# A layer kernel's attention score stacks: how the bf16 pieces are paired, laid out in DRAM and loaded

### What does this kernel compute?

```python
q = heads(x @ Wq.T)
k = heads(x @ Wk.T)
qb = q.reshape(B, H, nb, bs, dk)                    # bs = 128, dk = 8
zpad = jnp.zeros((B, H, bs, dk), dtype=x.dtype)
kp = jnp.concatenate([zpad, k], axis=2).reshape(B, H, nb + 1, bs, dk)
kw = jnp.concatenate([kp[:, :, :-1], kp[:, :, 1:]], axis=3)   # this block's keys and the last block's
scores = jnp.einsum('bhnrd,bhncd->bhnrc', qb, kw) * scale
scores = jnp.where(valid[None, None], scores, jnp.finfo(scores.dtype).min)
probs = jax.nn.softmax(scores, axis=-1)
```

### What does the change do?

The products of pieces are reordered, so that the query rows of a load are pieces 0 to m-1 and the key rows pieces 3-m to 2 of a key array stored in reverse order. The products are then (0,2), (1,1), (2,0), then (0,1), (1,0), then (0,0), the same six as before, with m = 3, 2 and 1 pieces. In DRAM the three pieces of one group lie next to each other. Six loads fill a stack's pieces instead of seven. A key row is kept in SBUF as eight chunks of 512 elements (1 KB) with a gap of 8 elements behind each, and `keys_of` finds a head's keys in them. The pad row takes two loads instead of one. The stores of a piece are issued when its own cast is there. One small tile (`rs_o`) moves into `hid`.

```diff
--- before.py
+++ after.py
@@ -33,10 +33,11 @@
 KV = DK + VR
 PAIRS_Q = [(i, j) for i in range(C) for j in range(i + 1)]
 NPK, NPQ = len(PAIRS_K), len(PAIRS_Q)
-PIECE_PAIRS = [(0, 0), (0, 1), (1, 0), (1, 1), (0, 2), (2, 0)]
-Q_PIECES = [(0, 2 * DK, (0, 0)), (2 * DK, 2 * DK, (1, 1)), (4 * DK, 2 * DK, (0, 2))]
-K_PIECES = [(0, 2 * DK, (0, 1)), (2 * DK, 2 * DK, (0, 1)), (4 * DK, DK, (2,)), (5 * DK, DK, (0,))]
-SROWS = DK * len(PIECE_PAIRS)
+STACK_ROWS = [(0, 3), (3, 2), (5, 1)]
+CHUNK = 4 * W
+GAP = 8
+KC = HPH * 2 * W // CHUNK
+SROWS = DK * sum(m for _, m in STACK_ROWS)
 MROW = SROWS
 PADROW = SROWS + 3
 BIG = 1e30
@@ -77,8 +78,8 @@
             return ctx.enter_context(nc.semaphore(name))
 
 
-        q_pieces = nc.dram_tensor("q_pieces", (NB, 3, HH, B, 128, W), BF16, kind="Internal").ap()
-        k_pieces = nc.dram_tensor("k_pieces", (NB + 1, 3, HH, B, 128, 2, W), BF16, kind="Internal").ap()
+        q_pieces = nc.dram_tensor("q_pieces", (NB, HH, B, 3, 128, W), BF16, kind="Internal").ap()
+        k_pieces = nc.dram_tensor("k_pieces", (NB + 1, HH, B, 3, 128, 2, W), BF16, kind="Internal").ap()
         lane_q = nc.dram_tensor("lane_q", (B, HH, 128, W), F32, kind="Internal").ap()
         lane_k = nc.dram_tensor("lane_k", (B, HH, 128, W), F32, kind="Internal").ap()
         lane_v = nc.dram_tensor("lane_v", (B, HH, 128, W), F32, kind="Internal").ap()
@@ -127,12 +128,12 @@
         mv_c = sb("mv_c", [128, B, 2])
         lnv_c = sb("lnv_c", [128, B])
         rstd_c = sb("rstd_c", [128, B])
-        rs_o = sb("rs_o", [128, BT])
         x1 = x_in
         x2_ring = sb("x2", [128, 3, B, D])
         z_ring = sb("z", [128, 2, B, D])
         hid = sb("hid", [128, FT, BT])
         hid_c = sb("hid_c", [128, HALF, BT])
+        rs_o = hid[:, FT - 1]
 
         sqk = sb("sqk", [128, 2, HH * BT])
         conv = sb("conv", [128, 3, HH * BT])
@@ -140,7 +141,7 @@
         x_next = tok[:]
         tok_next = sqk[:, 0].rearrange("p (b d) -> p b d", b=B)
         q_stack = sb("q_stack", [128, RING, HPH, W], BF16)
-        k_stack = sb("k_stack", [128, RING, HPH, 2 * W], BF16)
+        k_stack = sb("k_stack", [128, RING, KC, CHUNK + GAP], BF16)
         v_ext = sb("v_ext", [128, B, 2, H, VE])
         mx = sb("mx", [128, NG, HPH])
         nmx = sb("nmx", [128, HPH])
@@ -293,7 +294,7 @@
 
         inner = [(i, min(128, INTER - 128 * i)) for i in range(IT)]
         N_UNITS = B * H // 2
-        STACK_DMAS = len(Q_PIECES) + len(K_PIECES) + 1
+        STACK_DMAS = 2 * len(STACK_ROWS) + 1
         x_v = a["x"].rearrange("b (n p) d -> n p b d", p=W)
         out_v = a["out"].rearrange("b (n p) d -> n p b d", p=W)
 
@@ -378,24 +379,21 @@
                 b, hh = divmod(g, HH)
                 r = slot(n, g)
                 sp.dma_start(q_stack[MROW:MROW + 3, r], a["zero_rows"]).then_inc(stacks_in[r], 16)
-                qs = q_pieces[n, :, hh, b].rearrange("p (d h) t -> p d (h t)", d=DK)
-                ks = k_pieces[n, :, hh, b].rearrange("p (d h) k t -> p d (h k t)", d=DK)
-                for into, of, pairs in ((q_stack, qs, Q_PIECES), (k_stack, ks, K_PIECES)):
-                    for row, rows, ps in pairs:
-                        if len(ps) == 1:
-                            src = of[ps[0]]
-                        elif ps[0] == ps[1]:
-                            src = of[ps[0]:ps[0] + 1].broadcast_to([2, DK, of.shape[2]])
-                        else:
-                            src = of[ps[0]:ps[1] + 1:ps[1] - ps[0]]
-                        sp.dma_start(into[row:row + rows, r].rearrange("p h t -> p (h t)"), src
-                                     ).then_inc(stacks_in[r], 16)
+                for row, m in STACK_ROWS:
+                    rows = slice(row * DK, (row + m) * DK)
+                    sp.dma_start(q_stack[rows, r].rearrange("p h t -> p (h t)"),
+                                 q_pieces[n, hh, b, 0:m].rearrange("p (d h) t -> (p d) (h t)", d=DK)
+                                 ).then_inc(stacks_in[r], 16)
+                    sp.dma_start(k_stack[rows, r, :, 0:CHUNK],
+                                 k_pieces[n, hh, b, 3 - m:3].rearrange("p (d c e) k t -> (p d) c (e k t)", d=DK, c=KC)
+                                 ).then_inc(stacks_in[r], 16)
 
             def load_pad(n, r):
 
-                sp.dma_start(k_stack[PADROW:PADROW + 1, r],
-                             a["pad_row"][:, n * W:(n + 2) * W].rearrange("a (o t) -> a o t", o=1)
-                             .broadcast_to([1, HPH, 2 * W])).then_inc(pad_in[r], 16)
+                for e in range(CHUNK // (2 * W)):
+                    sp.dma_start(k_stack[PADROW:PADROW + 1, r, :, 2 * W * e:2 * W * (e + 1)],
+                                 a["pad_row"][:, n * W:(n + 2) * W].rearrange("a (o t) -> a o t", o=1)
+                                 .broadcast_to([1, KC, 2 * W])).then_inc(pad_in[r], 16)
 
             def next_stacks(n, g):
 
@@ -406,12 +404,12 @@
 
             def pieces_to_dram(n):
 
-                sp.wait_ge(piece3, n * 2 + 2)
-                for p in range(3):
-                    sp.dma_start(q_pieces[n, p].rearrange("h b p t -> p (h b) t"),
+                for p, cast in enumerate((piece1, piece2, piece3)):
+                    sp.wait_ge(cast, n * 2 + 2)
+                    sp.dma_start(q_pieces[n, :, :, p].rearrange("h b p t -> p (h b) t"),
                                  pieces[:, 0, p, :].rearrange("p (a t) -> p a t", t=W)).then_inc(pieces_out, 16)
                     for late in range(2):
-                        sp.dma_start(k_pieces[n + late, p, :, :, :, 1 - late].rearrange("h b p t -> p (h b) t"),
+                        sp.dma_start(k_pieces[n + late, :, :, 2 - p, :, 1 - late].rearrange("h b p t -> p (h b) t"),
                                      pieces[:, 1, p, :].rearrange("p (a t) -> p a t", t=W)).then_inc(pieces_out, 16)
 
             def outputs_out(n):
@@ -486,7 +484,7 @@
 
             sp.wait_ge(zeroed, 1)
             for p in range(3):
-                sp.dma_start(k_pieces[0, p, :, :, :, 0].rearrange("h b p t -> p (h b) t"),
+                sp.dma_start(k_pieces[0, :, :, p, :, 0].rearrange("h b p t -> p (h b) t"),
                              q_stack[:, 0, 0:HH * B, :]).then_inc(pad_out, 16)
             for dst, src in plain:
                 sp.dma_start(dst, src).then_inc(weights_in, 16)
@@ -782,7 +780,7 @@
 
             def output_rstd(n):
                 act.wait_ge(oss_done, n + 1)
-                rsqrt(rs_o[:], bank[6][:, 0:BT], rs_o[:], 1, 1.0 / D).then_inc(ors_ready, 1)
+                rsqrt(rs_o, bank[6][:, 0:BT], rs_o, 1, 1.0 / D).then_inc(ors_ready, 1)
 
             def y_stats(n):
                 act.wait_ge(y_ready, n + 1)
@@ -1208,7 +1206,7 @@
                 for hh in range(HH):
                     last = dve.scalar_tensor_tensor(out=o_n[:, hh].rearrange("p b t -> p (b t)"),
                                                     in0=o_t[:, hh].rearrange("p b t -> p (b t)"), scalar=-1.0,
-                                                    in1=rs_o[:], op0=ALU.mult, op1=ALU.mult)
+                                                    in1=rs_o, op0=ALU.mult, op1=ALU.mult)
                 last.then_inc(on_ready, 1)
 
             def y_of(n):
@@ -1453,6 +1451,10 @@
                 if b == B - 1:
                     last.then_inc(qkv_done, 1)
 
+            def keys_of(r, h):
+                c, e = divmod(h, HPH // KC)
+                return k_stack[:, r, c, 2 * e * W:2 * (e + 1) * W]
+
             def scores_max(n, u):
 
                 g, v = divmod(u, UPG)
@@ -1460,9 +1462,9 @@
                 if v == 0:
                     pe.wait_ge(stacks_in[r], turns(n, g) * 16 * STACK_DMAS)
                     if n == 0 and g < RING:
-                        pe.wait_ge(pad_in[r], 16)
+                        pe.wait_ge(pad_in[r], 32)
                     elif n == 1 and g < RING:
-                        pe.wait_ge(pad_in[r], 32)
+                        pe.wait_ge(pad_in[r], 64)
                     if g == DONE_EARLY and n:
 
                         pe.wait_ge(rn_ready, n * 2)
@@ -1478,7 +1480,7 @@
                     for s in range(W // SUB):
                         last = pe.matmul(pb[s * SUB:(s + 1) * SUB, hp * SPAN:(hp + 1) * SPAN],
                                          q_stack[:, r, 2 * v + hp, s * SUB:(s + 1) * SUB],
-                                         k_stack[:, r, 2 * v + hp, s * SUB:s * SUB + SPAN],
+                                         keys_of(r, 2 * v + hp)[:, s * SUB:s * SUB + SPAN],
                                          start=False, stop=True, skip_group_check=True)
                 last.then_inc(scores1, 1)
 
@@ -1510,7 +1512,7 @@
                 for hp in range(2):
                     for kb in range(2):
                         at = (hp * 2 + kb) * W
-                        last = pe.matmul(pb[:, at:at + W], k_stack[:, r, 2 * v + hp, kb * W:(kb + 1) * W],
```

(1 more changed line is left out.)

### What does the profiler show before the change?

How to read it: one execution, slowest core, us unless ns; L and a number is a source line. 1 busy time by engine, 2 the same in 40 slices (tenths; PEclk the granted TensorE clock), 3 DMA queues, 4 the chain that set the end, 5 groups by cost and what they waited for, 6 DMA issues and landing times.

```text
span 1441.5 us, 22091 instructions
## 1 busy us (share of the span) xinstructions
PE 1096.0 (76%) x8600; PEld 737.7 (51%) x8600; DVE 939.1 (65%) x2409; ACT 511.4 (35%) x1043; POOL 170.3 (12%) x251
## 2 busy tenths in 40 slices
PE   4477778676968897788779896879779887970587
PEld 2244545353546654666447653656446645750365
DVE  3612368796887577766777577765776678668801
ACT  2033254225423543226423542336322633360121
POOL 2000000300030001200040002100040004011300
PEclk9578979888989998899979998899889998995789
DMA  9202012102210022011200131002200100020000
GB/s 294 83 22 69 20 51 74 51 23 67 66 38 23 23 81 61 13 30 67 74 29 23 31 91 49 7 30 74 73 23 22 59 26 1 15 66 0 15 8 8
DMA packets 82824, 67.70 MB, mean 47 GB/s; under 512 B 47200, under 2 KB 74016, under 8 KB 81184
## 3 DMA queue, kind: packets, MB, share of 16 engines
q1 hardware_dynamic: 76320, 60.74, 13.8%
q10 hardware_dynamic: 6400, 5.54, 1.4%
HBM read 45.55 MB, written 20.32 MB: 46 GB/s over the span
## 4 chain that ended last, share of the span: by engine, by line
PE 47%; DVE 17%; DMA 13%; ACT 9%; SPq 7%; ACTq 3%; issue 3%; POOL 0%; DVEq 0%
DMA k_stack<-k_pieces 8%; PE bank L1423 7%; PE bank L1673 6%; PE bank L1415 6%; PE bank L1600 4%; SPq L391 4%; PE bank L1692 4%; PE bank L1528 3%; PE bank L1479 3%; DVE lane_buf L1157 3%; PE bank L1625 2%; DVE mx L978 2%; DVE state L1169 2%; PE bank L1395 2%; DVE state L1176 2%
## 5 line engine op out<-in xcount | busy, mean ns | idle before, releaser
L689 ACT ACTIVATE probs<-bank 128x512 f32<-128x512 f32 x256 | 151.1, 597 | 264.1 <-PE bank L1513 258.4
L1528 PE MATMUL bank<-probs,v_ext 128*9 128x128 f32 x2048 | 169.9, 289 | 23.4 <-ACT probs L689 22.8
L978 DVE TENSOR_REDUCE mx<-bank 128x2 f32<-128x320 f32 x256 | 120.7, 485 | 99.4 <-PE bank L1479 95.5
L1673 PE MATMUL bank<-feat_c,wgu 128*128 128x256 f32 (+1 forms) x384 | 104.4, 430 | 56.1 <-DVE hid_c L1224 49.2
L1474 PE MATMUL bank<-edge_mask,identb 128*128 128x64 bf16 x512 | 64.2, 211 | 101.9 <-DVE mx L978 52.8
L1508 PE MATMUL bank<-tri_mask,identb 128*128 128x512 bf16 x256 | 106.7, 417 | 21.5 <-DMA q_stack<-m_rows 21.5
L1528 PEld LDWEIGHTS bank<-probs,v_ext 128*9 128x9 f32 x2048 | 85.9, 93 | 70.8 <-issue 24.4
L338 POOL TENSOR_TENSOR lane_buf<-state,q_l 128x128 f32<-128x128 f32 x128 | 83.6, 682 | 323.9 <-DVEq L1182 323.9
L1673 PEld LDWEIGHTS bank<-feat_c,wgu 128*128 128x128 f32 (+1 forms) x384 | 78.6, 209 | 78.8 <-DVE hid_c L1224 51.1
L1157 DVE TENSOR_TENSOR lane_buf<-state,til 128x128 f32<-128x128 f32 x256 | 102.3, 399 | 17.8 <-POOL lane_buf L574 10.2
L1474 PEld LDWEIGHTS bank<-edge_mask,identb 128*128 128x128 bf16 x512 | 34.0, 103 | 155.7 <-DVE mx L978 67.2
(11 more groups left out here) (161 smaller groups left out, 1796.8 us busy)
## 6 DMA issues: line engine op xcount, KB each, us to landing
k_stack<-k_pieces SPq DMA_DIRECT2D x64, 128.0 KB
k_pieces<-conv SPq DMA_DIRECT2D x48, 128.0 KB, 2.6
q_stack<-q_pieces SPq DMA_DIRECT2D x96, 64.0 KB
k_stack<-k_pieces SPq DMA_DIRECT2D x64, 64.0 KB
k_l<-lane_k SPq DMA_DIRECT2D x8, 512.0 KB, 3.7
q_l<-lane_q SPq DMA_DIRECT2D x8, 512.0 KB, 5.2
q_pieces<-conv SPq DMA_DIRECT2D x24, 128.0 KB, 2.3
tok<-in_x SPq DMA_DIRECT2D x8, 256.0 KB, 2.7
```

Source lines behind the costliest of these rows:

```text
L689: act.activation(probs[:, u % 2], score_bank[u % 2][:], ACT.Exp, scale=float(DK) ** -0.5).then_inc(exp_done, 1)
L978: dve.tensor_reduce(mx[:, g, 2 * v:2 * v + 2], bank[1 + u % 2][:, 0:2 * SPAN].rearrange("p (h k) -> p h k", h=2), AX.X, ALU.max).then_inc( ...
L1528: last = pe.matmul(bank[5][row:row + VE, col:col + W], v_ext[:, b, kb, h, :], probs[:, u % 2, (hp * 2 + kb) * W:(hp * 2 + kb + 1) * W], st ...
L1673: last = pe.matmul(late_bank[i % 2][0:m, g * BT:(g + 1) * BT], wgu[:, k, g * INTER + 128 * i:g * INTER + 128 * i + m], fc[:, k], start=(k ...
```

### How fast was the old version?

| | |
|---|---|
| median of 3 runs | 1450.53 us (1445.96 to 2063.39) |
| the profiled execution's own time | 1443.33 us |
| its span | 1441.5 us |
| mean granted TensorE clock | 0.878 |
| TensorE matmul busy | 1096.0 us, 76% |
| VectorE busy | 939.1 us, 65% |
| ScalarE busy | 511.4 us, 35% |
| chain of waits, through `DMA k_stack<-k_pieces` | 8% |
| chain of waits, through SyncE's issue of the stack loads | 4% |

### What was expected?

Where the change acts, TensorE waits for score stacks and these for DMA; afterwards VectorE's maxima bound the next stretch. 1450.5 less 70.6 of waits, plus 16 given back, less 6 for the clock: about 1390 us, range 1366 to 1424.

### What happened to the run time?

New time over old: 0.9597, so faster.

The changed kernel took 1391.46 us, median of 4 runs (1390.1 to 1393.65), beside 1452.08 us for the kernel before. The ratio is 0.9597, with a 95% interval of 0.9562 to 0.9633. One of the four runs of the kernel before, 2063.39 us, was disturbed: the ratio leaves it out, and the median of the other three is 1450.53 us, from which the gain is 59.1 us.

What follows compares the result with a forecast made beforehand.

Steps and rivals of the forecast that it cites:

- The main cause: Stack loads: paired sources with two outermost entries put 448 KB on two engines, 9 us or more; 24, 16 or 8 rows spread it.
- The stretch that the share was read from: Trace stretch with one stack said to be alone in flight: DMA share 0.12, two engines of sixteen, 50 GB/s.
- The waits that should go, 70.6 us: TensorE's waits for stacks 26.1 us, pad row behind them 23.0, m rows 21.5; nearly all of 70.6 us should go.
- What would be given back, 16 us: VectorE's maxima, already waited for 52.8 us, bound the next stretch and give back 16 us.
- The clock, 6 us: TensorE: less idling keeps the clock from falling, a further gain of 6 us.
- The sum: Whole kernel: 1450.5 - 70.6 + 16 - 6, about 1390 us.
- How fast the loads land: Stack loads: some 48 KB on the busiest engine, 2 us hidden behind issues; last load lands 2 to 3 us after issue.
- The early stores, 3 us off the path: Storing at each cast leaves three stores behind the last one, taking about 3 us off the chain to the next stack.
- The 1 KB runs: Key loads: the 1 KB runs should not undo the gain from more engines.
- the feared way to a slower kernel: Eight-run key loads, 384 runs instead of 48, 3 us more on some 14 exposed stacks: about 1490 us; slower 0.03.

### Why was the prediction right?

**The main cause.** The kernel gained 59.1 us (1450.5 to 1391.5), most of it because the attention stacks now come in over most of the core's DMA engines and not over two. Before, a load took a pair of pieces that did not lie next to each other, so the source had an outer dimension of two. The DMA share was then 0.12 at 50 GB/s, which is two engines of sixteen, and the last load landed 9.56 us after its issue began. With neighbouring pieces, which merge with their rows into one dimension of 24, 16 or 8, the share rose to 0.77 and more, the rate to 178 GB/s, and the queue was empty 4.1 us after the last issue began. Putting one unused row between the pieces, with all else of the change kept, brought back a share of 0.16 and a landing of 8.6 us, and the kernel took 1424.1 us instead of 1391.5. The layout without the early stores took 1397.7 us where the kernel before took 1447.8, so it brings 50 us by itself.

The Trainium skill, page DMA: Bandwidth & Descriptors, section on why a DMA increments its semaphore by 16 and not by 1, says that a copy uses the largest number of engines up to 16 that divides the slowest dimension of both sides. The shares of 0.12 and 0.16 agree with it: it gives two engines for the pairs, and three or two for most of the loads with the unused row.

**The stretch that the share was read from.** The prediction read the share of 0.12 at 713 to 715 us as that of a stack alone in flight. It was not alone: the next stack's query loads were issued from 711.88, and as the share stayed at 0.12, they went over the same two engines. The reading holds all the same, as the block's stack before that had nothing behind it until 697.96, and shows the same share and nearly the same landing (chain in order of time; busy time by stretch, with PE, PEld, DVE, ACT, POOL, PEclk, DMA share, GB/s):

```profile
686.20 9.13 DMA k_stack<-k_pieces
```

```profile
690.00:692.00 2.00, 2.00 (x24) 1.24 (x21) 1.79 (x7) 1.07 (x2) 0.00 (x0) 1.00 0.13 53
```

**The waits that should go, 70.6 us.** They fell to 3.4 us: 26.1 to 0.3 for stacks, 23.0 to 2.5 for the pad row behind them, 21.5 to 0.6 for the m rows, the three rows of the row maximum. The m rows' loads are small and were not changed; they landed in up to 6.2 us before and in 1.8 us at most after, so it was right to count their wait as part of the stacks' cost. The gain is not even: 21.4 of the 51.8 us between the traces arise by the end of the first block, where the pad row's wait had been, and 6 to 7 us in each of four steady blocks.

**What would be given back, 16 us.** The waits for VectorE's maxima rose by 17.6 us. To this the prediction should have added the start: with the first stack in earlier, TensorE met an 8.7 us wait for VectorE's weight work instead. So 26.3 us were given back, 10 more than forecast.

**The clock, 6 us.** TensorE's busy time fell by 9.0 us (1096.0 to 1087.0) for the same matmuls. An estimate from the mean granted clock, 0.878 and then 0.883, gives 6 of the 9 us (1096.0 x 0.878 / 0.883 is 1089.8); the changed kernel's trace lacks 7 of 8600 matmul records, and how much of the rest that makes is open. In the stretch where TensorE had idled for the stack, the clock is 1.00 and not 0.50. It did not stop falling: in the same block it still stands at 0.50 from 694, where TensorE waits for VectorE.

**The sum.** TensorE's idle time fell by 42.8 us (345.5 to 302.7) and its busy time by 9.0, which is the span's 51.8 us. The named waits give 67.2 - 17.6 - 8.7 = 40.9 of the 42.8. The forecast took off 60.6 us (70.6 - 16 + 6). Against the traces its terms were 3.4 us too high for the waits, 10.3 us too low for what is given back and up to 3 us too low for the clock, so it was some 9 us too high beside their 51.8. That 1390 us still met 1391.5 us is in part luck: the sum started from the median of 1450.5 us, 7 us above the execution from whose trace its terms were read.

**How fast the loads land.** This step was mis-sized. The prediction had the busiest engine move 48 KB at the 25 GB/s that an engine showed when two were in use, 2 us hidden behind the issues. In fact the load moved 178 and 147 GB/s for two microseconds and then only 80 and 54, and was done 4.1 us after its last issue began, not 2 to 3. It cost nothing here: over the whole run TensorE waited 0.3 us for stacks.

**The early stores, 3 us off the path.** The prediction had the storing of each piece at its own cast take 3 us off the chain to the next stack. From the last cast to the stack's first issue the time fell from 7.0 to 3.3 us, as forecast. That this shortens the path was half right. With the slow loads left in place, early stores alone brought 27 us (1420.4 against 1447.8), since there the loads did end on the path. With the fast loads they bring some 6 us, by the changed kernel with its stores put back, which took 1397.7 us; all of it arises in two blocks, where m rows took 5.4 us to land beside the later stack, and none in the two steady blocks that were compared. The early stores alone gain 1.9%, the layout alone 3.5%, and both together 4.0%: in large part they remove the same waits.

**The 1 KB runs.** Each key row now comes in as eight runs of 1 KB. That they would not undo the gain was right, and the feared way to a slower kernel, long issues or landings from the short runs, did not show: with whole 8 KB rows the kernel took 1392.4 us. The short runs do not help either.

**What stopped the gain.** Where TensorE and VectorE used to wait for the stack, VectorE is now busy 33.9 of 36 us, and it holds 33% of the chain of waits against 17% before. A block went from 160.4 to 153.6 us. With the stores put back the stacks came some 3 us later and steady blocks still took 153.4 to 153.6 us, so loads that end sooner would give nothing there.

### What carries over to other kernels?

When a DMA takes long to land, look at the DMA share while it alone is in flight: 0.12 is two engines of sixteen. The cure here was an outer dimension with more rows, made by the layout in DRAM; longer runs changed nothing. Read a trace's terms against that trace's own time, not against a median of other runs. Count small loads that queue beside a slow one with its cost. Two changes that shorten the same wait do not add up; test each alone and each left out, and see which engine takes over before you price a third.

### What did the runs show of the hardware?

A high DMA share did not mean a high rate. In the kernel before, a share of 0.12 carried 50 GB/s, 25 for each of two engines. In the changed kernel one load ran at a share of 0.77 with 178 GB/s, then 0.92 with 147, then 0.96 with 80. Counting the share as engines, an estimate from these rows, that is 14, 10 and 5 GB/s for each. The number of engines alone does not set it, as another microsecond had a share of 1.00 with 200 GB/s (692 to 693 us), 12.5 for each. Nor does the share count engines that move data: with whole key rows one microsecond stood at 1.17, so packets that are open at the same time are counted together:

```profile
668.00:669.00 1.00, 1.00 (x21) 0.59 (x19) 0.97 (x4) 0.26 (x1) 0.00 (x0) 1.00 1.17 193
```

Over the whole run the main queue's packets took 13.8% of the engines' time before and 18.3% after for the same bytes; with whole key rows 19.4%, so the short runs are not the reason. The page's queue lines of the kernel before, of the changed one and of the one with whole rows:

```profile
q1 hardware_dynamic: 76320, 60.74, 13.8%
```

```profile
q1 hardware_dynamic: 88544, 60.75, 18.3%
```

```profile
q1 hardware_dynamic: 77792, 60.75, 19.4%
```

So packets stay open for longer with the new layout. What they wait for was not tried. The Trainium skill, page SBUF — State Buffer, section on the DMA port swizzle, says that DMA bandwidth depends on how many of 16 SBUF ports the partitions reach; a stack's last loads go to 8 and 16 partitions, and no run here tells whether that is the limit.
